# Joining, normalising and first-choice routing of three batches moved into the causal attention

## What was changed

Batches 0 to 2 are joined, measured, normalised, turned, routed and placed for their first choice in "stages" that are woven into the stream of max tiles of units 7, 11 and 15 (stream items, which run about a unit ahead of their unit's exponentials); each stage uses a slot of the max tiles' PSUM banks. Their 24 indirect writes are issued by GpSimd between its triangle selects. ScalarE takes a square root and an exponential for each of the three batches between its exponentials. Batch 3's first choice and all second choices stay behind the attention, in one block with the experts (no block boundary between routing and experts). Routing tables are written by GpSimd at the start of the attention. Some buffers share memory.

```diff
+    EARLY = range(B - 1) if causal else ()
+    STAGE_COST = {"join": (1.8, 5.5), "turn": (1.8, 1.4), "logits": (1.2, 0.8), "count": (0.6, 4.2)}
...
+        stages = {4 * b + 7: {2: ("join", b), 12: ("turn", b), 15: ("logits", b), 22: ("count", b)} for b in EARLY}
...
-        LATE_AT = {LAST + 4: ("join", 0, 0), LAST + 6: ("join", 0, 1), LAST + 8: ("join", 1, 0), LAST + 10: ("join", 1, 1),
-                   LAST + 12: ("join", 2, 0), LAST + 14: ("join", 2, 1), LAST + 15: ("turn", 3, 0), LAST + 17: ("back", 3, 0),
-                   LAST + 19: ("join", 3, 0)}
+        FETCH_AT = {(4 * b + 4) * NQ_ + (LAG + 2) * NPAIR: b for b in EARLY}
+        OUT_AT, SPREAD_AT = ({s + d: b for s, b in FETCH_AT.items()} for d in (16, 18))
+        LATE_AT = {LAST + 15: ("turn", 3, 0), LAST + 17: ("back", 3, 0), LAST + 19: ("join", 3, 0)}
...
+                def stage_read(kind, b, slot):
+                    both = k.ps[:, slot:slot + 2, :]
+                    ts = slice(b * TB, (b + 1) * TB)
+                    if kind == "join":
...
+                        nc.vector.tensor_tensor(rows, rows, both, ALU.add).then_inc(a_read, 1)
+                        dve.wait_ge(a_read, stage_at["join", b] + 1)
+                        r.ch.link(measure(nc, k, a.dst, range(ts.start, ts.stop)))
+                        combine(nc, k, r.ch, r.mean, r.var, r.dif, r.var_ready, ts)
+                    elif kind == "turn":
+                        nc.vector.tensor_scalar(k.hT[:, b * L:(b + 1) * L].rearrange("p (h n) -> p h n", h=2), both,
+                                                r.ln2[:, 0:1], r.ln2[:, 1:2], ALU.mult, ALU.add).then_inc(a_read, 1)
+                    elif kind == "logits":
+                        r.centre(k.ps[:, slot, 0:P].rearrange("p (t e) -> p t e", e=E), ts)
+                        dve.wait_ge(r.ex_go, b + 1)
+                        dve.sem_inc(a_read, 1)
+                    else:
+                        r.places(0, ts, k.ps[:, slot, 0:P], k.ps[:, slot + 1, 0:P], r.totb[:], r.incb[:], r.keepb[:], b > 0)
+                        dve.sem_inc(a_read, 1)
+                        r.carry(b)
...
+                    if x in PLAIN_AT:
+                        pb = PLAIN_AT[x]
+                        scales(nc, dve, r.ch, r.var, r.mean, r.rstd, r.shift, r.sd_ready, r.rstd_ready,
+                               slice(pb * TB, (pb + 1) * TB), pb + 1)
+                        r.plain(pb)
+                    if x in CHOOSE_AT:
+                        r.choose(CHOOSE_AT[x])
...
+                def sqrt_of(b):
+                    ts = slice(b * TB, (b + 1) * TB)
+                    act.wait_ge(r.var_ready, b + 1)
+                    nc.scalar.activation(r.var[:, ts], r.var[:, ts], ACT.Sqrt).then_inc(r.sd_ready, 1)
...
+                            if waiting and (u * NP_ + n) * NPAIR >= SEND_FROM[waiting[0][0]]:
+                                send_next()
...
+        routing = route(nc, k, r, c)
         with nc.Block() as block:
             @block.gpsimd
             def _(pool):
+                routing.gpsimd(pool)
                 for e in range(E):
```

More of the change, by code:

```diff
@@ L1451, in turn_list @@
                     push((u, half, t))
+                    nth += 1
+                    if nth in stages.get(u, ()):
+                        push((u, stages[u][nth], STAGE))
                 due.append([2, (u, half, None)])
@@ L1456, in attend @@
     ITEMS = turn_list()
+    stage_at = {stage: x for x, (u, stage, t) in enumerate(ITEMS) if t == STAGE}
     turned_at = {(u, half): x for x, (u, half, t) in enumerate(ITEMS) if t is None}
@@ L1479, in plan @@
         for u, half, t in ITEMS:
[L1480 removed]
+            done += top_cost(t)[1] / total if t and t != STAGE else 0
             due_at.append(done - lead)
@@ L1490, in put @@
             u, half, t = ITEMS[x]
-            cost = top_cost(t)
+            cost = top_cost(t, half)
             pe = max(pe, read[x - 2] + 0.1 if x >= 2 else 0.0) + cost[0]
@@ L1547, in attend, with item_from @@
                    LAST + 30: ("join", 3, 0)}
-    INVERT_AT = {min(x for s in range(INVERT_STEP + 5 * b, len(STEPS)) for x in STEPS[s]): b for b in range(B - 1)}
+    step_of = {x: s for s in range(len(STEPS)) for x in STEPS[s]}
+    def item_from(s):
+        return min(x for x, at in step_of.items() if at >= s)
+    if causal:
+        INVERT_AT = {item_from(s + 6): b for s, b in FETCH_AT.items()}
+        step_at = {stage: step_of[x] for stage, x in stage_at.items()}
+        SQRT_AT = {step_at["join", b] + 4: b for b in EARLY}
+        EXP_AT = {step_at["logits", b] + 2: b for b in EARLY}
+        PLAIN_AT = {item_from(step_at["join", b] + 6): b for b in EARLY}
+        CHOOSE_AT = {item_from(step_at["logits", b] + 4): b for b in EARLY}
+        SEND_FROM = {b: step_at["count", b] + 4 for b in EARLY}
+        for b in EARLY:
+            assert PLAIN_AT and [y for y, c in PLAIN_AT.items() if c == b][0] <= stage_at["turn", b]
+            assert [y for y, c in CHOOSE_AT.items() if c == b][0] <= stage_at["count", b]
+            assert step_at["join", b] >= [s for s, c in SPREAD_AT.items() if c == b][0] + 4, (b, step_at)
+    else:
+        INVERT_AT = {item_from(INVERT_STEP + 5 * b): b for b in range(B - 1)}
+        SQRT_AT = EXP_AT = PLAIN_AT = CHOOSE_AT = SEND_FROM = {}
     LATE_TURNS = [LATE_AT[s] for s in sorted(LATE_AT)] + [("turn", 3, 1), ("back", 3, 1), ("join", 3, 1)]
@@ L1651, in spread, with causal_sums @@
                                                          [[VA * L, n // HD], [0, HD], [1, L]])).then_inc(den_in[b], 16)
+                def causal_sums(s):
+                    if s in FETCH_AT:
+                        b = FETCH_AT[s]
+                        for half in range(2):
+                            sp.wait_ge(stored[half], (4 * b + 4) * HG * 16)
+                        if b == 0:
+                            sp.dma_start(wo[:, 0, :], m_wo).then_inc(wo_in, 16)
+                        sums_in(b)
+                        num_load(b)
+                    if s in OUT_AT:
+                        b = OUT_AT[s]
+                        sp.wait_ge(inverted, b + 1)
+                        sums_out(b)
+                    if s in SPREAD_AT:
+                        b = SPREAD_AT[s]
+                        sp.wait_ge(few_out, (b + 1) * 16)
+                        spread(b)
+                    if s == LAST_FETCH:
+                        for half in range(2):
+                            sp.wait_ge(stored[half], (NU - 1) * HG * 16)
+                        sums_in(B - 1)
+                        num_load(B - 1)
                 def early_sums(s):
@@ L1714, in top_turn @@
                     slot = slot_of(x)
+                    if t == STAGE:
+                        pe.wait_ge(a_read, x - 1)
+                        stage_turn(*half, slot)
+                        return
                     if t is None:
@@ L1859, in _ @@
                         invert(INVERT_AT[x])
+                    if t == STAGE and half[0] == "join":
+                        weigh_sums(half[1])
+                    if x in PLAIN_AT:
[5 more added lines that the diff above has]
+                        r.choose(CHOOSE_AT[x])
                     dve.wait_ge(a_filled, x + 1)
+                    if t == STAGE:
+                        stage_read(*half, slot)
+                        continue
                     if t is None:
@@ L1976, in _ @@
                             copy_out(u, 0)
+                        if t % 2 == 0 and u * NQ_ + t // 2 in SQRT_AT:
+                            sqrt_of(SQRT_AT[u * NQ_ + t // 2])
+                        if t % 2 == 0 and u * NQ_ + t // 2 in EXP_AT:
+                            exps_of(EXP_AT[u * NQ_ + t // 2])
                         if t % 2 == 0:
@@ L1982, in _ @@
                                              k.ps[:, B_BANK + bank_of(u, t), 0:width(n)], ACT.Exp).then_inc(exped, 1)
+                for s, b in SQRT_AT.items():
+                    if s >= NU * NQ_:
+                        sqrt_of(b)
+                for s, b in EXP_AT.items():
+                    if s >= NU * NQ_:
+                        exps_of(b)
                 copy_out(NU - 1, 1)
@@ L2397, in send_copies, with routing_state, tables @@
-def send_copies(nc, k, r, i, tiles):
+def routing_state(nc, k, r, sb):
+    r.mean, r.var, r.rstd, r.dif, r.shift = (sb("ro_" + n, [P, NT]) for n in ("mean", "var", "rstd", "dif", "shift"))
+    r.lg, r.ex, pick, taken = (k.row[:, at, :, :].rearrange("p b d -> p (b d)").rearrange("p (t e) -> p t e", e=E) for at in (3, 4, 5, 0))
+    r.pick, r.taken = [pick], [taken]
+    r.few = k.row[:, 1, :, :]
+    r.pickb = sb("ro_pickb", [P, NT, E], BF16)
+    r.c1, r.slot, r.slots = (sb("ro_" + n, [P, TB, E]) for n in ("c1", "slot", "slots"))
+    r.totb, r.incb, r.keepb = (sb("ro_" + n, [P, E, TB]) for n in ("totb", "incb", "keepb"))
+    r.before = sb("ro_before", [P, 1, E])
```

(131 more changed lines are left out.)

397 lines of the change are left out of this document (148 added, 249 removed).

## The program it belongs to

```
scores = jnp.where(causal, q k^T, neg);  ctx = softmax(scores) @ v
hidden = resid + (ctx @ o_w + o_b)
xt = layer_norm(hidden, ln2_w, ln2_b).reshape(T, D)
...
probabilities = softmax(xt @ router_w)          # T x 16
first choice, second choice of each token       # taken in order, up to the capacity
each chosen row -> its expert: gelu(x fc1 + b1) fc2 + b2, weighted and summed
```

## Where the time went without the edit

| what | us |
|---|---|
| profiled execution, its own time | 1883.42 |
| its span in the profile | 1881.7 |
| last statistics of batch 3 done (attention over) | 1612.3 |
| first indirect write of rows starts | 1632.5 |
| last indirect write of rows starts | 1715.3 |
| first expert's rows are read from | 1721.8 |
| last expert's matmuls done | 1842.6 |

### Profiler output for the unedited kernel

One profiled execution on the slowest core, in us unless ns is written; L12 is line 12 of the kernel. 1 busy time (PEld: TensorE's weight loads), 2 busy tenths in 40 slices (PEclk: granted clock), 3 DMA queues, 4 the chain that ended last, 5 costly groups with the idle time before them and its releaser, 6 DMA issues. The chain is left out here.

```text
span 1881.7 us, 40578 instructions
## 1 busy us (share of the span) xinstructions
PE 1577.8 (84%) x15433; PEld 765.6 (41%) x15434; DVE 1440.4 (77%) x2340; ACT 1189.8 (63%) x2254; POOL 952.9 (51%) x1187
## 2 busy tenths in 40 slices
PE   5789999978999999999999936899999999603992
PEld 3456888542333333333323423333333334502772
DVE  5786567768999999999999677788888886770224
ACT  5232344255999999999988754677777777301333
POOL 2117476364888888888878616122112211373552
PEclk9899999978999999999999967899999999656996
DMA  6393454141111110110121106112111122112544
GB/s 234 90 151 119 145 172 154 60 148 38 24 22 40 22 22 24 28 34 22 23 66 31 33 16 177 23 41 40 31 36 41 41 67 63 62 49 61 147 130 158
DMA packets 106682, 135.77 MB, mean 72 GB/s; under 512 B 30736, under 2 KB 66896, under 8 KB 105920
## 3 DMA queue, kind: packets, MB, share of 16 engines
q1 hardware_dynamic: 96336, 100.90, 21.8%
q0 software_dynamic: 10160, 32.36, 5.2%
HBM read 90.72 MB, written 45.34 MB: 72 GB/s over the span
## 5 line engine op out<-in xcount | busy, mean ns | idle before, releaser
L1871 DVE TENSOR_REDUCE ba_at_top<-ps 128x2 f32<-128x1024 f32 x512 | 586.4, 1215 | 32.8 <-PE ps L1733 30.9
L1981 ACT ACTIVATE ba_at_ring<-ps 128x512 f32<-128x512 f32 x1024 | 556.8, 597 | 60.0 <-PE ps L1759 42.7
L2027 POOL TENSOR_TENSOR ba_at_ring<-ba_at_ring,rb_near 128x256 f32<-128x256 f32 (+2 forms) x640 | 483.4, 790 | 142.9 <-ACT ba_at_ring L1981 142.4
L1871 DVE TENSOR_REDUCE ca_at_top<-ps 128x2 f32<-128x1024 f32 (+3 forms) x384 | 348.0, 953 | 70.7 <-PE ps L1743 34.5
L1981 ACT ACTIVATE ca_at_ring<-ps 128x512 f32<-128x512 f32 (+1 forms) x640 | 318.8, 553 | 104.5 <-PE ps L1759 102.5
L1759 PE MATMUL ps<-qop,kop 49*128 49x512 bf16 (+3 forms) x1792 | 320.2, 366 | 31.6 <-DMA qop<-ca_at_negm 5.8
L1778 PE MATMUL ps<-ba_at_ring,ba_at_low 128*32 128x256 f32 (+1 forms) x4864 | 329.5, 357 | 11.0 <-ACT ba_at_osb L1968 9.4
L1733 PE MATMUL ps<-kop,qop 48*128 48x512 bf16 (+3 forms) x1792 | 313.2, 365 | 26.3 <-DVE ca_at_top L1871 11.6
L2017 POOL TENSOR_SCALAR_AFFINE_SELECT ca_at_ring<-ca_at_ring 128x512 f32<-128x512 f32 x128 | 81.3, 648 | 353.6 <-ACT ca_at_ring L1981 353.6
L1759 PEld LDWEIGHTS ps<-qop,kop 49*128 49x128 bf16 x1792 | 81.4, 93 | 346.1 <-ACT ba_at_ring L1981 186.8
L1778 PE MATMUL ps<-ca_at_ring,ca_at_low 128*32 128x256 f32 (+1 forms) x2816 | 192.3, 354 | 11.5 <-issue 8.2
(11 more groups left out here) (411 smaller groups left out, 2124.1 us busy)
## 6 DMA issues: line engine op xcount, KB each, us to landing
cs_fc<-in_fc_w SPq DMA_DIRECT2D x32, 256.0 KB
qop<-qk_parts SPq DMA_DIRECT2D x64, 96.0 KB
kop<-qk_parts SPq DMA_DIRECT2D x64, 96.0 KB
qk_parts<-ba_at_ring SPq DMA_DIRECT2D x18, 256.0 KB, 3.2
qk_parts<-ca_at_ring SPq DMA_DIRECT2D x18, 256.0 KB, 3.7
ex_xi<-expert_rows_in SPq DMA_DIRECT2D x16, 258.0 KB, 3.3
expert_rows_in<-gm_zero SPq DMA_DIRECT2D x1, 4096.0 KB
expert_rows_out<-gm_zero SPq DMA_DIRECT2D x1, 4096.0 KB
```

Source lines behind the costliest of these rows:

```text
L1871: nc.vector.tensor_reduce(top[:, k0 // CH, half, :, pair, i % HB], k.ps[:, slot:slot + 2, 0:k1 - k0], AX.X, ALU.max).then_inc(a_read, 1)
L1981: nc.scalar.activation(ring[:, ring_of(u, n) * HG + t % HG, 0:width(n)], k.ps[:, B_BANK + bank_of(u, t), 0:width(n)], ACT.Exp).then_inc(ex ...
L2027: ins = nc.gpsimd.tensor_tensor(w, w, a.near[:, u % NG * HG + j, lo - (i - 1) * P:hi - (i - 1) * P], ALU.mult)
```

## Timing with the edit

The edit cost 2.3% of the run time.

The change makes the kernel slower: 1928.08 us (1926.68 to 1929.15, four runs) against 1881.91 us (1881.27 to 1884.97) before, a ratio of 1.023 with a 95% interval of 1.0212 to 1.0249. The profiled execution's span is 1927.3 us, 45.6 us above the 1881.7 of before.

The account below looks back on a forecast made before the run. Behind the attention, GpSimd's 64 back-to-back indirect writes were taken as the bound, after VectorE's chain to the first places. Sum: 1882.5 - 29 - 5 + 18 = 1866 us, 8 times in 10 between 1849 and 1882.

Parts of the forecast that it names:

- The routing behind the attention: From the last statistics on: last indirect write starts 75 us after them, against 103, giving back 28 us, plus about 1.
- the block boundary: Behind the attention, between routing and experts: its removal gives back about 1 us more.
- The joins' leaving the last unit: Last unit of the attention: six half-joins, three scalings and 24 tiles of statistics leave it, estimated at 5 us.
- The attention would grow by 18 us: Inside the attention: of 45 us, about 12 fit in slack, some more in the maxima's lead; ScalarE costs a few us.
- the lead of the row maxima over their use: Inside the attention: row maxima are ready ahead of use, which absorbs some more of the 45 us beyond slack's 12.
- The other side: Inside the attention: VectorE's stages hold up row maxima in full, with ScalarE round trips; grows 40 us, 1888 us; slower: 0.12.

## Review

### Why the prediction was wrong

It forecast 1866 us (1849 to 1882), faster; 1928.1 us was measured, slower by 2.3%. Step by step:

**The routing behind the attention would give back 29 us: right, with some luck in the parts.** From the last statistics of batch 3 to the first read of an expert's rows it is 79.5 us instead of 109.5, which is 30.0 us. Up to the start of the last indirect write it gave back 25.9 us where 28 were forecast: 20.5 us to the first places (forecast 19.4), 15 us from there to the second choice's writes, and the last write starts 77.1 us after the last statistics (forecast 75). From that write to the read it gave back 4.1 us where 1 was forecast for the block boundary.

**The joins' leaving the last unit would give back 5 us: about right, as far as the runs show it.** With the join and routing of the three batches left out altogether, the last stretch of the attention was 3.9 us shorter than before. The units ahead of it were 4.3 us longer in that run, nearly all of it TensorE's waits for the DMA of the row maxima (5.1 us instead of 1.1). The changed kernel has only 0.6 us of those in its attention, so they are no cost of the change itself.

**The attention would grow by 18 us for the stages (the join and routing work of batches 0 to 2 woven into it): this is the step that failed.** From the copy of values in its second unit to the last statistics the attention grew by 71.5 us, from 399.4 to 470.9, and the stages are all of it: with them left out that stretch took 399.8 us, and the kernel 1854.5 us, 73.6 less. The prediction had the work itself about right (15 us a batch on VectorE, 5 on TensorE; the traces have 16.7 and 7.0). But it let slack take part of it: 4 us per unit on VectorE, 2 on TensorE, and the lead of the row maxima over their use; and it counted VectorE's share only, as if TensorE's overlapped with it. None of that slack took any of it, and the two shares add: 50.0 us on VectorE and 21.0 on TensorE are 71.0 us, and 71.1 were measured. That the sum meets the measured time so closely is partly chance, as the waits of 4 us just named and a lower clock are in it too.

Four runs bear on the price. The join's matmuls computed three times (13 to 14 us more on TensorE in all) cost 13.1 us in the total and 16.9 in the attention. The statistics computed four times (14.8 us more on VectorE) cost 13.0 and 14.9. The choosing and placing left out (18.4 us less on VectorE) gave back 19.8 and 18.8. And spreading the same work of two batches over three units each, where three units' slack was to be had, gave 1933.0 us: nothing back. So the price is close to one us per us on either engine, and spreading it out doesn't lower it.

**The other side was named, with a price of 1888 us.** It said that VectorE's stages would hold up the row maxima in full, so that the attention grows by 40 us. The mechanism was half of what happened; it lacked TensorE's share, and counted too little for VectorE's: that is 50.0 us before any of TensorE's 21.0.

**The main cause of the 46 us, outright:** joining and routing three batches inside the attention costs 23.7 us a batch, 71 in all (with that work left out the attention took 399.8 us instead of 470.9), because VectorE's and TensorE's added work are both paid in full there, while the part behind the attention gets only 30 us shorter. Those 30 are about what the 24 writes of GpSimd took that went with the batches (24 times 1.31 us is 31): behind the attention VectorE's and TensorE's work on these batches lay mostly under the writes, so moving it freed next to nothing.

**Why idle time of 15% on VectorE and 8% on TensorE takes nothing** is shown in part. In the attention TensorE fills score tiles for ScalarE, and max tiles for VectorE in two slots of PSUM, from one program in fixed order. In the two units with batch 0's stage TensorE was idle 13.4 us of 77.2, of which at least 8.0 us waiting for max tiles that VectorE had not read or for stage inputs, and VectorE was idle 15.1, of which 5.5 for stage matmuls. Much of the idle time is what the other engine's work looks like from this side, as batch 0's join shows: TensorE waits 1.7 us, works 3.5, and VectorE waits 3.6. This is the Trainium skill's rule too, in PSUM — Partial Sum Buffer, "Engine vs sequencer instructions": matmuls start and complete in program order; the trace agrees: at the first join TensorE stood 1.7 us for its input, and the max tile behind it came only after the join's 3.5 us. Cutting VectorE's blocks into pieces of about 1 us behind the max tiles gave nothing: it moved TensorE's waits from the slots (4.0 to 1.3 us) to the stage inputs (up to 3.9 us each), which now came later, and left the total at 1930.9 us. Which other order would let the shares overlap, if any, is open.

**The clock is a part that the prediction did not have.** In the second of batch 0's two units the granted clock was 0.81, while it was 1.00 in the unit behind them and in such units of the kernel before, and the mean of a max product rose from 0.326 to 0.362 us over the two. It fell where TensorE had stood and waited, as in these two stretches of 10 us (us, busy PE, PEld, DVE, ACT, POOL, granted clock, DMA share, GB/s): busy 7.2 us in the first, clock 0.53 in the second.

```profile
1373.50:1383.50 10.00, 7.19 (x94) 2.52 (x94) 8.91 (x17) 5.75 (x13) 2.65 (x4) 0.96 0.00 1
1383.50:1393.50 10.00, 8.92 (x84) 3.26 (x86) 8.54 (x21) 3.47 (x7) 0.64 (x1) 0.53 0.30 81
```

Seen from TensorE, the 71.1 us are 21.0 of stage matmuls, 22.9 more for the same other matmuls (the attention's clock was 0.92 with the stages and 1.00 without), and 27.2 more of standing idle. With the choosing left out the same 5066 matmuls were busy 9.6 us less. So a part of "paid in full" goes through the clock, and by this count it is 22.9 us of TensorE's time; how much of that would have been idle time at the full clock can't be told from these runs, as nothing here changes the clock alone.

**ScalarE's square roots and exponentials** for the three batches cost two table loads of 1.28 us and about 0.5 us of work per batch; at batch 0's root it was 2.8 us from the last exponential before to the first one after. TensorE waited 0.8 us for exponentials in the two units of 77.2, so they seem a small part; leaving them out alone wasn't tried.

### What to carry to other kernels

Before moving work under a stage that looks 85 to 92% busy, ask whether its idle time comes in pieces that anything can use: where two engines hand tiles to each other through two slots, each in fixed order, an engine's idle time can be the other's work, and added work on both should then be priced as the sum of both, not as the excess over the slack of the fuller one. Price the move per engine, then compare it with what it frees: here 24 us of added work per batch (16.7 on VectorE and 7.0 on TensorE) freed 10. What was worth moving was the part that waits on an otherwise free engine: the 24 writes of GpSimd account for about all of the 30 us, and the work that had to move with them cost more than twice that.

### What the runs showed of the hardware that was not expected

- The granted clock fell in a stage that never seemed idle: TensorE was busy for 83% of the 77 us with batch 0's stage, none of its waits was longer than 2.9 us, and its clock averaged 0.81 over 45 us of it. Over the attention the same other matmuls took 22.9 us more than with the stages left out.
- Two switches of ScalarE's tables with a small root between them took 2.8 us in all (1352.74 to 1355.55), 1.28 us for each load. The Trainium skill, ScalarE: Activation LUTs, "What ACT_TABLE_LOAD costs", gives 1283 ns for the load, which the trace confirms, and about 1380 ns for a drain beside it. This stretch shows none: load, root, load and the next exponential follow each other without a gap, so here a switch costs the 1.28 us measured.
- The mark in the attention's second unit (GpSimd's copy of the next unit's values) wandered by 8 us among eight executions (1207.9 to 1216.4) of programs that are nearly the same up to there. Part of it goes with the clock: the stretch from the copy before to this one took 40.0 to 40.5 us in the four executions where the granted clock was 0.84 to 0.87 in it, and 42.3 to 43.3 in the four where it was 0.75 to 0.78. Stretches are better compared from a mark inside the trace than from the span's start.
